# Attention normalised in the context instead of in the probabilities, with the row sums spread through DRAM

## What was changed

The exponentials are transposed as they are, and the rows are divided by their sums only in the context. ScalarE accumulates the 16 columns of row sums of a graph in a 128x128 tile; TensorE transposes it into ps_ctx in step 1 of the next iteration, and VectorE inverts 16 rows of 128. ScalarE issues a DMA of these 8 KB to DRAM in step 3, waits for it in step 4 and issues four DMAs that spread them over 32 partitions each (256 KB in SBUF). The context of all 8 heads is one block in step 4, VectorE multiplies it by the spread inverses in step 5, and GpSimd splits it into high and low parts in steps 6 and 7, which ScalarE and VectorE did before. The 256 reciprocals of VectorE and the 512 scalings of GpSimd go. The transposes and their copies come one step sooner. GpSimd also applies norm 1 (y1) in VectorE's place and takes its other work in another order.

```diff
         row_max, neg_max = sb("row_max", [P, 2, T]), sb("neg_max", [P, 2, T])
-        row_sum, inv_sum = sb("row_sum", [P, 2, T]), sb("inv_sum", [P, 2, T])
+        row_sums = [sb(f"row_sums{p}", [P, P]) for p in range(2)]
+        inv_rows = sb("inv_rows", [H * T, P])
+        inv_wide = sb("inv_wide", [P, T, N])
+        inv_dram = nc.dram_tensor("inv_dram", (T, G, T, P), F32, kind="Internal").ap()
         probs = [sb(f"probs{p}", [P, T, N]) for p in range(2)]
-        attn = [sb(f"attn{p}", [P, T, N]) for p in range(2)]
-        attn_t = sb("attn_t", [P, H, T, N])
+        ctx_norm = sb("ctx_norm", [P, T, N])
+        attn_t_first = [sb(f"attn_t_first{p}", [P, G, T, N]) for p in range(2)]
+        attn_t_last = sb("attn_t_last", [P, G, T, N])
         ctxt = (sb("ctxt_hi", [P, T, N], F32R), sb("ctxt_lo", [P, T, N], F32R))
         out_sb = [sb(f"out_sb{p}", [P, T, F]) for p in range(2)]
...
             def attn_transposed(i, g):
-                wait_count(pe, s_attn, i, H, g + 1)
+                wait_count(pe, s_exp, i, H, g + 1)
                 wait_count(pe, s_attn_copied, i, H, g - 1)
-                transposed(ps_t[g % 2], attn[g % 2]).then_inc(s_attn_t, 1)
-            def context(i, ft):
-                for c in range(T):
-                    for j in range(G):
-                        h = G * ft + j
-                        last = mm(ps_ctx[D * j:D * j + D, ft, :], v_sb[i[1] % 2][:, c, D * h:D * h + D],
-                                  attn_t[:, h, c, :], start=(c == 0), stop=(c == T - 1))
+                transposed(ps_t[g % 2], probs[g % 2]).then_inc(s_attn_t, 1)
+            def sums_transposed(i):
+                wait_count(pe, s_exp, i, H, H)
+                wait_count(pe, s_ctx_norm, i, 1, 0)
+                if at_start(i, 0):
+                    pe.wait_ge(s_bias_copied, 1)
+                nc.tensor.transpose(ps_ctx[:, 0, :P], row_sums[i[1] % 2][:, :], ident[:, :]).then_inc(s_sums_t, 1)
+            def context(i):
+                for ft, attn_t in enumerate((attn_t_first[i[1] % 2], attn_t_last)):
+                    for c in range(T):
+                        for j in range(G):
+                            h = G * ft + j
+                            last = mm(ps_ctx[D * j:D * j + D, ft, :], v_sb[i[1] % 2][:, c, D * h:D * h + D],
+                                      attn_t[:, j, c, :], start=(c == 0), stop=(c == T - 1))
                 return last
...
                         m = shifted(i, -1)
                         wait_count(pe, s_attn_copied, m, H, H)
-                        context(m, 1).then_inc(s_ctx, 1)
+                        wait_count(pe, s_v_copied, m, 1, 1)
+                        wait_count(pe, s_inv, m, 1, 1)
+                        context(m).then_inc(s_ctx, 1)
...
-                    if head_there(i, g - 3):
-                        attn_transposed(i, g - 3)
+                    if head_there(i, g - 2):
+                        attn_transposed(i, g - 2)
+                    if g == 1 and there(i, -1):
+                        sums_transposed(shifted(i, -1))
...
-                    if g == 2 and there(i, -1):
-                        m = shifted(i, -1)
-                        wait_count(pe, s_attn_copied, m, H, G)
-                        wait_count(pe, s_v_copied, m, 1, 1)
-                        wait_count(pe, s_ctx_lo, m, 1, 0)
-                        if at_start(m, 0):
-                            pe.wait_ge(s_bias_copied, 1)
-                        context(m, 0).then_inc(s_ctx_half, 1)
...
             def exponentials(i, g):
                 p = g % 2
+                m = shifted(i, g // H)
                 wait_count(act, s_negmax, i, H, g + 1)
-                wait_count(act, s_attn, i, H, g - 1)
+                wait_count(act, s_attn_t, i, H, g - 1)
+                if g % H == 0:
+                    wait_count(act, s_sums_t, m, 1, -1)
                 for t in range(T):
                     last = nc.scalar.activation(probs[p][:, t, :], masked[p][:, t, :], ACT.Exp,
                                                 bias=neg_max[:, p, t:t + 1], scale=SCALE2,
-                                                accum_out=row_sum[:, p, t:t + 1])
+                                                accum_out=row_sums[m[1] % 2][:, T * g + t:T * g + t + 1])
                 last.then_inc(s_exp, 1)
             def attn_copy(i, g):
                 wait_count(act, s_attn_t, i, H, g + 1)
                 used = shifted(i, g // H)
-                wait_count(act, s_ctx if g % H >= G else s_ctx_half, used, 1, 0)
-                nc.scalar.activation(attn_t[:, g % H, :, :], ps_t[g % 2][:, :, :], copy)\
+                if g % H < G:
+                    wait_count(act, s_ctx, used, 1, -1)
+                    held = attn_t_first[used[1] % 2]
+                else:
+                    wait_count(act, s_ctx, used, 1, 0)
+                    held = attn_t_last
+                nc.scalar.activation(held[:, g % G, :, :], ps_t[g % 2][:, :, :], copy)\
                   .then_inc(s_attn_copied, 1)
             def iteration(i):
                 for g in range(H):
-                    if head_there(i, g - 4):
-                        attn_copy(i, g - 4)
+                    if head_there(i, g - 3):
+                        attn_copy(i, g - 3)
+                    if g == 3 and there(i, -1):
+                        m = shifted(i, -1)
+                        wait_count(act, s_inv, m, 1, 1)
+                        if there(m, -1):
+                            wait_dma(act, s_inv_wide, shifted(m, -1), INV_INC)
+                        nc.scalar.dma_start(inv_dram.rearrange("f g t q -> (f g t) q"), inv_rows[:, :])\
+                          .then_inc(s_inv_out[m[1] % 2], 16)
                     if g == 4 and there(i, -1):
                         m = shifted(i, -1)
-                        wait_count(act, s_ctx, m, 1, 1)
-                        wait_count(act, s_out, m, 1, 0)
-                        nc.scalar.activation(ctxt[0][:, :, :], ps_ctx[:, :, :], copy).then_inc(s_ctx_hi, 1)
+                        wait_dma(act, s_inv_out, m)
+                        wait_count(act, s_ctx_norm, m, 1, 0)
+                        for j in range(G):
+                            nc.scalar.dma_start(inv_wide[D * j:D * j + D, :, :],
+                                                inv_dram[:, j, :, :].rearrange("f t q -> f (t q)")
+                                                .unsqueeze(0).to_broadcast([D, T, N]))\
+                              .then_inc(s_inv_wide[m[1] % 2], 16)
...
-            def inverse_sums(i, g):
-                p = g % 2
-                wait_count(dve, s_exp, i, H, g + 1)
-                wait_count(dve, s_attn, i, H, g - 1)
-                v.reciprocal(inv_sum[:, p, :], row_sum[:, p, :]).then_inc(s_inv, 1)
...
+                    if g == 2 and there(i, -1):
+                        m = shifted(i, -1)
+                        wait_count(dve, s_sums_t, m, 1, 1)
+                        if there(m, -1):
+                            wait_dma(dve, s_inv_out, shifted(m, -1))
+                        v.reciprocal(inv_rows[:, :], ps_ctx[:H * T, 0, :P]).then_inc(s_inv, 1)
...
                     if g == 5 and there(i, -1):
                         m = shifted(i, -1)
-                        wait_count(dve, s_ctx_hi, m, 1, 1)
-                        v.tensor_tensor(ctxt[1][:, :, :], ps_ctx[:, :, :], f32(ctxt[0][:, :, :]), ALU.subtract)\
-                         .then_inc(s_ctx_lo, 1)
+                        wait_count(dve, s_ctx, m, 1, 1)
+                        wait_dma(dve, s_inv_wide, m, INV_INC)
+                        wait_count(dve, s_ctx_lo, m, 1, 0)
+                        v.tensor_tensor(ctx_norm[:, :, :], ps_ctx[:, :, :], inv_wide[:, :, :], ALU.mult)\
+                         .then_inc(s_ctx_norm, 1)
...
-                    if g == 6 and there(i, 4):
-                        m = shifted(i, 4)
-                        wait_count(dve, s_rstd1, m, 1, 1)
-                        wait_count(dve, s_y1t, m, 1, 0)
-                        normalised(y1, x_sb[m[1] % 2], mv1, rstd1).then_inc(s_y1, 1)
...
-                    if head_there(i, g):
-                        inverse_sums(i, g)
...
+            for p in range(2):
+                gp.memset(row_sums[p][:, :], 1.0).then_inc(s_sums_set, 1)
...
-            def normalised_attention(i, g):
-                p = g % 2
-                wait_count(pool, s_inv, i, H, g + 1)
-                wait_count(pool, s_attn_t, i, H, g - 1)
-                pass_waits(pool, s_passed)
-                for t in range(T):
-                    last = gp.tensor_scalar(attn[p][:, t, :], probs[p][:, t, :], inv_sum[:, p, t:t + 1], 0.0,
-                                            ALU.mult, ALU.add)
-                last.then_inc(s_attn, 1)
...
+                    if head_there(i, g):
+                        negative_maxima(i, g)
+                    if g == 0 and there(i):
+                        m = i
```

(80 more changed lines are left out.)

## The computation

```python
def reference(x, adj, L0_gnn_W, Wq, bq, Wk, bk, Wv, bv, Wo, bo):
    # graph layer
    deg = jnp.sum(adj, axis=-1, keepdims=True)
    agg = jnp.einsum('bij,bjf->bif', adj, x) / jnp.maximum(deg, EPS)
    out = relu(jnp.einsum('bnf,of->bno', jnp.concatenate([x, agg], axis=2), W))
    # attention layer
    scores = jnp.einsum('bhqd,bhkd->bhqk', q, k) * SCALE
    scores = scores * (adj_matrix + bond_matrix)[:, None, :, :]
    attn = jax.nn.softmax(scores, axis=-1)
    ctx = jnp.einsum('bhqk,bhkd->bhqd', attn, v)
    return jnp.einsum('bse,fe->bsf', ctx, Wo) + bo
    # both layers: h = relu(layernorm(x)); x = x + layer(h, adj)
```

## Where the time went without the edit

| | |
|---|---|
| median time | 637.94 us |
| span of the profiled execution | 635.9 us |
| PE, PEld busy | 605.3 us (95%), 552.7 us (87%) |
| DVE, ACT, POOL busy | 559.5 us (88%), 543.2 us (85%), 458.3 us (72%) |
| POOL attn (scaling of the probabilities) | 512 of 513 ns |
| ACT copy ctxt_hi from PSUM | 32 of 590 ns |
| DVE inv_sum (reciprocal of 2 columns) | 256 of 152 ns |
| ACT's idle time ahead of the exponentials, released by POOL neg_max | 51.3 us |
| DMA out<-out_sb, issue to landing | 2.8 us, median |
| DMA mask<-adjq_sb (SBUF to SBUF), issue to landing | 2.3 us, median |
| DMA share of its 16 engines | 56.3% |

### Its profile

One profiled execution on the slowest core, in us unless ns is written; L12 is line 12 of the kernel. 1 busy time (PEld: TensorE's weight loads), 2 busy tenths in 40 slices (PEclk: granted clock), 3 DMA queues, 4 the chain that ended last, 5 costly groups with the idle time before them and its releaser, 6 DMA issues.

```text
span 635.9 us, 21274 instructions
## 1 busy us (share of the span) xinstructions
PE 605.3 (95%) x5510; PEld 552.7 (87%) x5510; DVE 559.5 (88%) x2147; ACT 543.2 (85%) x1604; POOL 458.3 (72%) x1000
## 2 busy tenths in 40 slices
PE   3788999999999999999999999999999999999975
PEld 3677999999999999999999999999999999999764
DVE  4789999999999999999999999999999999998763
ACT  3338989889988889998988999888899989888995
POOL 2238878777787877778787777878777787876673
PEclk9899999999999999999999999999999999999999
DMA  5266565556566655655655565665556556665430
GB/s 182 66 174 160 142 168 163 150 136 169 157 161 161 158 145 135 173 157 160 162 151 151 132 175 158 155 166 149 144 139 174 161 151 171 169 150 127 113 84 35
DMA packets 50852, 94.28 MB, mean 148 GB/s; under 512 B 9217, under 2 KB 9218, under 8 KB 50818
## 3 DMA queue, kind: packets, MB, share of 16 engines
q1 hardware_dynamic: 50818, 93.89, 56.3%
HBM read 26.74 MB, written 8.39 MB: 55 GB/s over the span
## 4 chain that ended last, share of the span: by engine, by line
PE 89%; DVE 4%; issue 3%; ACT 3%; POOL 1%; POOLq 0%; DMA 0%; DVEq 0%; ACTq 0%; SPq 0%
PE ps_front L300 48%; PE ps_t L309 17%; PE ps_s L327 10%; PE ps_ctx L343 9%; PE ps_front L309 4%; ACT probs L470 2%; DVE masked L590 1%; DVE y L577 1%; POOL attn L756 0%; DVE kq L716 0%; DVE l_sum L622 0%; ACT attn_t L480 0%; DVE stats L567 0%; DVE out_sb L612 0%; ACT kq L554 0%
## 5 line engine op out<-in xcount | busy, mean ns | idle before, releaser
L756 POOL TENSOR_SCALAR attn<-probs,inv_sum 128x256 f32<-128x256 f32 x512 | 255.6, 513 | 109.5 <-issue 40.8
L470 ACT ACTIVATE probs<-masked,neg_max 128x256 f32<-128x256 f32 x512 | 256.8, 507 | 51.7 <-POOL neg_max L746 51.3
L590 DVE CUSTOM_DVE_ANT_0 masked<-ps_s,mask 128x256 f32<-128x256 f32 x512 | 193.6, 415 | 25.3 <-PE ps_s L327 17.1
L309 PE MATMUL ps_t<-ident,attn 128*128 128x128 f32 x1024 | 155.8, 274 | 7.1 <-ACT attn_t L480 5.3
L480 ACT ACTIVATE attn_t<-ps_t 128x512 f32<-128x512 f32 x256 | 151.2, 591 | 0.5 <-PE ps_t L309 0.5
L309 PEld LDWEIGHTS ps_t<-ident,attn 128*128 128x128 f32 x1024 | 116.6, 140 | 21.9 <-issue 14.3
L327 PE MATMUL ps_s<-kq_stack 96*128 96x256 f32 x512 | 119.0, 314 | 0.0
L470 ACT ACTIVATION_READ_ACCUMULATOR probs<-masked,neg_max 128x1 f32 x512 | 100.0, 195 | 0.0
L327 PEld LDWEIGHTS ps_s<-kq_stack 96*128 96x128 f32 x512 | 77.7, 190 | 12.9 <-DVE row_max L590 12.4
L300 PE MATMUL ps_front<-w_hi,h1t_hi 128*128 128x256 f32 x256 | 76.2, 298 | 6.2 <-DVE h1t_lo L651 6.2
L300 PE MATMUL ps_front<-w_hi,h1t_lo 128*128 128x256 f32 x256 | 73.0, 285 | 0.0
(11 more groups left out here) (75 smaller groups left out, 1506.1 us busy)
## 6 DMA issues: line engine op xcount, KB each, us to landing
kq_stack<-kq SPq DMA_DIRECT2D x384, 128.0 KB, 2.7
x_sb<-x SPq DMA_DIRECT2D x32, 256.0 KB, 2.8
adjt_sb<-adjt SPq DMA_DIRECT2D x32, 256.0 KB, 4.3
adjq_sb<-adjq SPq DMA_DIRECT2D x32, 256.0 KB, 2.8
mask<-adjq_sb SPq DMA_DIRECT2D x32, 256.0 KB, 2.3
out<-out_sb SPq DMA_DIRECT2D x32, 256.0 KB, 2.8
w_raw<-w SPq DMA_DIRECT2D x1, 512.0 KB, 4.2
w_raw<-wo SPq DMA_DIRECT2D x1, 256.0 KB
```

The source lines that it names most:

```text
L309: last = nc.tensor.transpose(dst[:, f, t * P:t * P + P], src[:, t, f * P:f * P + P], ident[:, :])
L470: last = nc.scalar.activation(probs[p][:, t, :], masked[p][:, t, :], ACT.Exp, bias=neg_max[:, p, t:t + 1], scale=SCALE2, accum_out=row_sum ...
L590: last = v.tensor_tensor_reduce(out=masked[p][:, t, :], in0=ps_s[p][:, t, :], in1=mask[m][:, t, :], scale=1.0, scalar=LOWEST, op0=ALU.mult ...
L756: last = gp.tensor_scalar(attn[p][:, t, :], probs[p][:, t, :], inv_sum[:, p, t:t + 1], 0.0, ALU.mult, ALU.add)
```

## Expected

TensorE was taken to bound the steady state. Stalls of 13 us, less 3 us of saved TensorE work and 2 us at the start, plus 2 us at the end, gave 10 us slower: 648 us, range 631 to 667.

## On the chip

The edit cost 17.2% of the run time.

The changed kernel takes 748.9 us (median of 4 runs, 745.5 to 752.4) against 638.7 us before: 1.172 times as long (95% interval 1.169 to 1.175), 110 us slower.

A forecast was written before the change was run, and what follows sets the result against it.

The forecast's parts named there:

- TensorE bounds the middle, so the work taken off GpSimd and VectorE earns nothing: Steady state: TensorE busy for all of 360 us, 18.5 us an iteration; removing GpSimd's scaling and VectorE's reciprocals gains nothing.
- TensorE's own work shrinks by 0.1 us an iteration: On TensorE, dropping the second context block and its slow scores outweighs the added transpose: about 3 us gained in all.
- The best case of the prediction, 633 us: Issues hide behind ScalarE's work and waiting, TensorE stays full, 3 us come whole, ends give 2 more; faster: chance 0.30.
- ScalarE is held by five issues and a wait: ScalarE's queue: net 0.5 to 2.6 us more occupation, stalling TensorE about 0.4 us an iteration, 13 us.
- the round trip by DRAM: At the end of the kernel, the inverses' way through DRAM costs 2 us.
- Gains at the start: At the kernel's start, the shorter chain of a head saves 2 us.

## Looking back

### Why the prediction was wrong

The prediction was slower by 10 us, 648 us, with a range up to 667; measured were 748.9 us. The direction was right, the size wrong by a factor of eleven.

**The main cause.** The inverses of the row sums now reach the context by a write to DRAM (2.4 us), four issues on ScalarE (about 2 us) and a spread that lands 4.5 us after its issue (medians over the run), and this way lies in every iteration, on a closed loop. TensorE's output product, early in an iteration, waits for GpSimd's split of the scaled context. TensorE's queue is in order, so the transposes and the transposed sums behind that product come late, and with them ScalarE's exponentials and the write behind them in its queue. Then follow the wait for the write, the issues, the landing, the multiplication, the split and the next output product. The iteration is as long as this loop, 21.9 us in the mean, where TensorE's work took 18.5. With the DMAs left out and a constant in place of the inverses the kernel took 671.3 us, so the DMAs with their waits are 78 of the 110 us. Of these, 55 us are there already when ScalarE issues and waits as it does but nobody awaits the spread (726.0 us), and 23 us more come with awaiting it.

That a loop sets the pace, and not load, is shown by an edit that changes only order: norm 1 (1.1 us on GpSimd, an engine busy for less than half of the span) placed behind the low part of the split in place of ahead of it took the changed kernel from 748.9 to 732.9 us. By the loop alone, 31 to 38 us should have come back, and half came. The chain of waits of that kernel suggests why: every other iteration it goes by the copy of v behind the issues. With the DMAs on SyncE's queue, where another loop runs through the same split, the same swap took the iteration from 21.4 to 20.4 us and the kernel from 738.8 to 712.9 us.

**Step by step.**

- *TensorE bounds the middle, so the work taken off GpSimd and VectorE earns nothing.* No run contradicts it: GpSimd's busy time fell from 458 to 321 us, and no kernel with this work taken off was faster than before. But TensorE no longer bounds the middle of the changed kernel, where it is busy for 321 of 360 us.
- *TensorE's own work shrinks by 0.1 us an iteration.* Not seen. With neither DMAs nor the long reciprocal the iteration was still 18.9 us. Its chain of waits shows why: the slow scores did not vanish with the first context block but stand ahead of the one block (0.40 us in place of 0.24), the sums cost 0.11 us, and the output product ran 0.28 us longer, waiting for GpSimd's later split. The best case of the prediction, 633 us, supposed this term; the nearest kernel run took 653.2 us.
- *ScalarE is held by five issues and a wait.* The mechanism was right and its parts were well sized: an issue of the spread takes 0.49 us in the median (0.31 to 2.03), and the wait with the issues holds ScalarE 2.8 us in step 4. The step that failed is what that costs TensorE: the prediction saw the next graph's parts come 2 us late, but charged only about 0.4 us an iteration, weighing what ScalarE has to do against its free time. Free time elsewhere does not cover a block at one place. The copy of v stands right behind the issues, TensorE's next product needs it, and the delay comes back by the loop. With the DMAs on ScalarE and nobody awaiting the spread the kernel took 726.0 us, 55 us above the one without DMAs: 1.7 us an iteration.
- *The landing of the spread.* The prediction counted the round trip by DRAM once, at the end (2 us). There it takes 4.6 us, and it comes in every iteration, between VectorE's inversion and its multiplication, and the next output product depends on it. This term was missing. Awaiting the landing costs 23 us on top of ScalarE's DMAs (748.9 against 726.0 us). What it would cost with ScalarE free stays open: with all DMAs on SyncE's queue the kernel took 738.8 us, 67 us above the one without DMAs, but there the spread was issued behind loads and stacks that wait for VectorE, and the chain of waits goes by that queue and not by the write.
- *The inversion.* The prediction gave it no price. The one reciprocal of 16x128 takes 0.94 us against 0.15 us for one of 2 columns; it stands in VectorE's queue behind the masked scores of step 2, and TensorE waits for it ahead of the context block, since the sums lie in ps_ctx, which the block writes. With a reciprocal of 2 columns, and no DMAs in either kernel, the time fell from 671.3 to 653.2 us, 18 us.
- *Gains at the start.* The prediction took off 2 us. None came: the context block of step 4 starts for the first graph at 69.3 us before, at 72.2 us in the changed kernel, and at 70.2 us in the kernel without DMAs and long reciprocal.

Taken away in this order, the 110 us are 78 for the DMAs and their waits, 18 for the long reciprocal, and 14 for the rest of the new order, each with what TensorE's clock adds where it falls; taken away in another order the shares could differ, as the waits overlap. Of the 14, 0.3 us in each of 32 iterations is 10. That the remainder is the split on GpSimd and the bunched scores is read from the chain of waits; neither was put back alone, so their shares stay open.

### What to carry to other kernels

Ahead of a change that puts a DMA, or any long way over several engines, between two steps of a software pipeline, follow the result to the instruction that needs it in the queue of the full engine, and from there back to the way's own start: if it closes within one iteration, its whole length must fit into the iteration, whatever the engines' load is. A transfer's price lies in such a loop and not in its bytes (DMA share 0.60 before, 0.57 after), and it is paid in each iteration. A wait or an issue on a compute engine's queue is charged to the instruction behind it, so ask who needs that one, and not whether the engine has free time on average.

### What the runs showed of the hardware

**Reciprocal by columns.** A reciprocal of 2 columns took 153 ns and one of 128 columns 941 ns: (941 - 153) / 126 is 6.3 ns a column, while the masked scores, 256 columns in 420 ns, took at most 1.6. The one of 128 columns thus costs 0.79 us more than one of 2, in every iteration. The Trainium skill, "VectorE: DVE Perf Modes", section "Walkthrough: the 8-slice pipeline in each mode", describes it as an iterative divide with a repeat count of 8. The 6.3 ns against 1.6 agree with a cost per column several times that of another operation.

**The landing under load.** Pieces of 64 KB landed a median of 4.5 us after their issue when ScalarE issued them beside SyncE's loads and stacks (1.9 to 5.9 us), and 2.2 us when they stood behind these in SyncE's own queue (1.8 to 3.3 us). At the end of the changed kernel, where the other transfers are nearly over (DMA share 0.13 from 720 to 740 us), the last spread landed in 2.0 us (chain of waits):

```profile
734.53 1.34 DMA inv_dram<-inv_rows
735.89 0.31 ACTq L520
...
737.19 1.97 DMA inv_wide<-inv_dram
```

**VectorE held by GpSimd.** In the kernel without DMAs and with the short reciprocal, whose order on GpSimd puts the low part of the adjacency beside x1, the timeline near the start shows:

```profile
20.63 1.26 POOL L784 TENSOR_TENSOR at_lo<-adjt_sb,at_hi 128x512 fp32r<-128x512 f32 x1
20.77 1.67 DVE L637 SCALAR_TENSOR_TENSOR x<-l_sum,x_sb 128x512 f32<-128x512 f32 x1
```

The operation takes 0.69 us at this place in the kernel before, where GpSimd's comes later, and here it ends 0.55 us after GpSimd's. The Trainium skill, "SBUF — State Buffer", section "SBUF: two separate sides", states that a VectorE operation with two SBUF inputs and a GpSimd operation that reads SBUF exclude each other for a whole instruction. 1.67 us in place of 0.69 agrees. It makes this operation 1 us longer at the start of the first graph; what that adds to the whole was not measured.
